# Turning attention sums by transposes, with the two halves added afterwards by ScalarE and VectorE

**Profile.** The page is one execution under the profiler, slowest core; times in us unless marked ns, Lnnn a source line. Parts: engine busy times, 40 slices in busy tenths (PEclk is TensorE's granted clock), DMA queues, the critical chain, the costliest instruction groups (busy, mean ns, idle before and its releaser), DMA issues.

```text
span 3823.2 us, 51772 instructions
## 1 busy us (share of the span) xinstructions
PE 3534.7 (92%) x15304; PEld 2593.3 (68%) x15304; DVE 3175.5 (83%) x5295; ACT 2790.2 (73%) x5185; POOL 2869.2 (75%) x2244
## 2 busy tenths in 40 slices
PE   6999999999999989999899999999999998999963
PEld 5666666666677767776677767777767776777632
DVE  6999688995899869997799968999689986999742
ACT  5777777876777868777677777877777786787720
POOL 2989768885788848888488876888678884888800
PEclk9999999999999999999999999999999999999976
DMA  4000120002222241222322222222422223122266
GB/s 129 6 12 15 45 67 23 23 20 81 77 72 72 67 124 46 68 72 77 119 72 72 70 87 86 66 70 69 123 76 72 72 67 102 50 67 70 80 217 225
DMA packets 267978, 289.63 MB, mean 76 GB/s; under 512 B 144048, under 2 KB 144560, under 8 KB 267696
## 3 DMA queue, kind: packets, MB, share of 16 engines
q1 hardware_dynamic: 267696, 286.31, 24.7%
HBM read 168.82 MB, written 100.66 MB: 70 GB/s over the span
## 4 chain that ended last, share of the span: by engine, by line
PE 47%; DVE 26%; issue 14%; POOL 5%; ACT 4%; DMA 3%; SPq 1%; ACTq 0%; POOLq 0%; DVEq 0%
DVE total_bank L725 14%; PE score_bank L904 6%; PE sum_bank L1023 6%; PE score_bank L906 6%; PE sum_bank L1017 6%; DVE tile_max L673 5%; POOL probs_low L435 5%; PE max_bank L839 5%; PE score_bank L869 4%; PE side_bank L869 3%; PE side_bank L958 3%; DVE total_bank L719 3%; DVE crow_max L748 2%; ACT probs_high L535 1%; ACT probs L532 1%
## 5 line engine op out<-in xcount | busy, mean ns | idle before, releaser
L435 POOL TENSOR_TENSOR probs_low<-probs,probs_high 128x512 fp32r<-128x512 f32 x2048 | 2628.2, 1308 | 374.7 <-PE sum_bank L1023 260.0
L532 ACT ACTIVATE probs<-score_bank 128x512 f32<-128x512 f32 x2048 | 1234.9, 603 | 528.8 <-PE score_bank L906 373.4
L673 DVE TENSOR_REDUCE tile_max<-max_bank 128x1 f32<-128x512 f32 x1920 | 1291.9, 683 | 200.5 <-PE max_bank L839 173.7
L725 DVE TENSOR_TENSOR total_bank<-total_bank,probs 128x512 f32<-128x512 f32 x1856 | 1281.5, 690 | 75.8 <-ACT probs L532 49.8
L535 ACT ACTIVATE probs_high<-score_bank 128x512 fp32r<-128x512 f32 x2048 | 1232.6, 602 | 0.0
L1023 PE MATMUL sum_bank<-probs_low,values 128*128 128x512 f32 x2048 | 852.4, 416 | 27.8 <-POOL probs_low L435 18.3
L904 PE MATMUL score_bank<-queries,keys_high 128*128 128x512 f32 x2048 | 844.2, 412 | 18.5 <-ACT probs_high L535 6.4
L839 PE MATMUL max_bank<-keys_high,search_q 128*128 128x512 f32 x1792 | 791.7, 442 | 55.5 <-DVE tile_max L673 54.6
L1017 PE MATMUL sum_bank<-probs_high,values 128*128 128x512 f32 x2048 | 816.4, 399 | 1.9 <-ACT sums_t L507 1.8
L906 PE MATMUL score_bank<-queries_shift,keys_low 128*128 128x512 f32 x2048 | 813.7, 397 | 0.0
L1023 PEld LDWEIGHTS sum_bank<-probs_low,values 128*128 128x128 f32 x2048 | 384.5, 188 | 253.0 <-POOL probs_low L435 184.0
(11 more groups left out here) (158 smaller groups left out, 3326.4 us busy)
## 6 DMA issues: line engine op xcount, KB each, us to landing
x_in<-in_x SPq DMA_DIRECT2D x64, 1024.0 KB, 5.7
resid<-in_x SPq DMA_DIRECT2D x56, 1024.0 KB, 5.7
out<-resid SPq DMA_DIRECT2D x56, 1024.0 KB, 4.9
search_q<-queries SPq DMA_DIRECT2D x64, 256.0 KB, 2.7
lat_scratch<-parts SPq DMA_DIRECT2D x128, 128.0 KB, 2.6
side_split<-lat_scratch SPq DMA_DIRECT2D x120, 128.0 KB, 3.0
mix_scratch<-parts SPq DMA_DIRECT2D x120, 128.0 KB, 2.7
side_split<-mix_scratch SPq DMA_DIRECT2D x96, 128.0 KB, 3.0
```

The costliest lines, as they stand in the source:

```text
L435: nc.gpsimd.tensor_tensor(probs_low[:, t % NL, :], probs[:, t % NE, :], raw(probs_high[:, t % NE, :]), ALU.subtract).then_inc(probs_low_re ...
L532: nc.scalar.activation(probs[:, t % NE, :], score_bank[t % 2][:, :], ACT.Exp).then_inc(probs_ready, 1)
L673: nc.vector.reduce_max(out, searched[:, :], AX.X).then_inc(max_taken, 1)
L725: nc.vector.tensor_tensor(total[:, :] if t == KEYTILES - 1 else total_bank[:, :], total_bank[:, :], probs[:, t % NE, :], ALU.add).then_inc ...
```

**Timings so far.**

| what | value |
|---|---|
| median of 3 runs | 3832.22 us (3829.38 to 3833.48) |
| the profiled execution | 3824.95 us, its span 3823.2 us |
| TensorE matmuls busy | 3534.7 us (92%) |
| VectorE busy | 3175.5 us (83%) |
| ScalarE busy | 2790.2 us (73%) |
| GpSimd busy | 2869.2 us (75%) |
| mean granted clock of TensorE | 0.971 |
| chain that ended last | PE 47%, DVE 26%, issue 14%, POOL 5%, ACT 4% |
| VectorE normalize multiply (L736), 128x256 | 64 times, mean 425 ns |
| VectorE multiply-add of the concept side (L758), 128x64 | 240 times, mean 278 ns |
| VectorE reciprocal (L732) | 64 times, mean 175 ns |
| ScalarE copy of 128x512 (L507) / of 128x256 (L516) | 599 ns / 422 ns |

**Computes.**

```python
th = conv1x1(x, w_theta); ph = conv1x1(x, w_phi); g = conv1x1(x, w_g)   # 64 channels, 4096 pixels
lat = softmax(th^T ph) g                                                # self attention, 4096 x 4096
sa_out = gamma_sa * conv1x1(lat, w_o) + x
enc = conv1x1(sa_out, w_theta)
lat2 = softmax(enc^T concepts) concepts                                 # 256 concepts
out = gamma_moca * conv1x1(lat2, w_o) + sa_out
```

**Modification.**

`turn` no longer folds. Each 128-query piece of the sums is turned whole by a transpose into 128 columns of `side_bank[1]`, the two halves side by side, and the ones product goes to `side_bank[0]`. The reciprocal becomes a step of its own (`invert`, tile 6). ScalarE writes the first half times the reciprocal (`scale_lat`, after tile 8, four copies), and VectorE adds the second half times the reciprocal (`normalize`, tile 9, four instructions). The splitting of the result into high and low parts moves two tiles later, and TensorE waits for `clat_ready` and `inv_ready` where the banks are now shared. At the end of a batch the same steps follow each other without tiles between them.

```diff
+            def scale_lat(b, j):                          # ScalarE
+                kb = b * BLOCKS + j
+                turned = side_bank[1][:, :].rearrange("p (s h c) -> p s h c", s=SUBS, h=2)
+                act.wait_ge(inv_ready, kb + 1)
+                if b > 0:
+                    act.wait_ge(mix_low, kb - BLOCKS + 1 + FIRST)
+                for s in range(SUBS):
+                    last = nc.scalar.activation(kept(j)[:, s, :], turned[:, s, 0, :], ACT.Copy, scale=inv[:, s:s + 1])
+                last.then_inc(lat_scaled, 1)
...
+                    if t == ACT_SCALE and not first:
+                        scale_lat(b, j - 1)
...
+            def invert(b, j):                             # VectorE
+                kb = b * BLOCKS + j
+                dve.wait_ge(sums_turned, kb + 1 + FIRST)
+                nc.vector.reciprocal(inv[:, :], side_bank[0][:, 0:SUBS]).then_inc(inv_ready, 1)
+
             def normalize(b, j):
                 kb = b * BLOCKS + j
-                turned = side_bank[1][:, 0:SUBS * (LATENT + 1)].rearrange("p (s c) -> p s c", s=SUBS)
-                dve.wait_ge(sums_turned, kb + 1 + FIRST)
-                nc.vector.reciprocal(inv[:, :], turned[:, :, LATENT]).then_inc(inv_ready, 1)
-                dve.wait_ge(inv_ready, kb + 1)
-                if not (isinstance(b, int) and b == 0):
-                    dve.wait_ge(mix_low, kb - BLOCKS + 1 + FIRST)
-                nc.vector.tensor_tensor(kept(j), turned[:, :, 0:LATENT],
-                                        inv[:, :].unsqueeze(2).to_broadcast([PART, SUBS, LATENT]), ALU.mult)\
-                    .then_inc(lat_ready, 1)
+                turned = side_bank[1][:, :].rearrange("p (s h c) -> p s h c", s=SUBS, h=2)
+                dve.wait_ge(lat_scaled, kb + 1)
+                for s in range(SUBS):
+                    last = nc.vector.scalar_tensor_tensor(kept(j)[:, s, :], turned[:, s, 1, :], inv[:, s:s + 1],
+                                                          kept(j)[:, s, :], ALU.mult, ALU.add)
+                last.then_inc(lat_ready, 1)
...
                     if t == DVE_TURN and not first:
+                        invert(b, j - 1)
+                    if t == DVE_TURN + 3 and not first:
                         normalize(b, j - 1)
...
-                at = s * (LATENT + 1)                     # TensorE, turn
-                mm(side_bank[1][:, at:at + LATENT], sums_t[:, s * PART:(s + 1) * PART], fold[:, :],
-                   start=True, stop=True)
-                last = mm(side_bank[1][:, at + LATENT:at + LATENT + 1], total[:, s * PART:(s + 1) * PART],
+                nc.tensor.transpose(side_bank[1][:, s * PART:(s + 1) * PART], sums_t[:, s * PART:(s + 1) * PART],
+                                    ident[:, :])
+                last = mm(side_bank[0][:, s:s + 1], total[:, s * PART:(s + 1) * PART],
                           ones[:, :], start=True, stop=True)
...
+                        if side >= 1 and PE_TURN[t] == 0:
+                            pe.wait_ge(clat_ready, kb - BLOCKS + FIRST)
...
                         if PE_CONCEPT[t] == "enc":
+                            pe.wait_ge(inv_ready, kb)
                             pe.wait_ge(clat_ready, kb - BLOCKS + FIRST)
...
-ACT_LAT, POOL_LAT = 10, 8
+ACT_SCALE, ACT_LAT, POOL_LAT = 8, 12, 10
```

More of the change, by code:

```diff
@@ L159, in attention_kernel @@
         sums_copied, sums_turned = sem("sums_copied"), sem("sums_turned")
-        inv_ready, lat_ready = sem("inv_ready"), sem("lat_ready")
+        inv_ready, lat_scaled, lat_ready = sem("inv_ready"), sem("lat_scaled"), sem("lat_ready")
         lat_high, lat_low = sem("lat_high"), sem("lat_low")
@@ L485, in project @@
                     copy_sums(b - 1, BLOCKS - 1)
+                    scale_lat(b - 1, BLOCKS - 1)
                     lat_high_step(b - 1, BLOCKS - 1)
@@ L599, in finish @@
                 copy_sums(b, BLOCKS - 1)
+                scale_lat(b, BLOCKS - 1)
                 lat_high_step(b, BLOCKS - 1)
@@ L698, in project @@
                 elif not (isinstance(b, int) and b == 0):
+                    invert(b - 1, BLOCKS - 1)
                     normalize(b - 1, BLOCKS - 1)
@@ L809, in finish @@
             def finish(b):
+                invert(b, BLOCKS - 1)
                 normalize(b, BLOCKS - 1)
@@ L1042, in finish @@
             def finish(b):
-                if not isinstance(b, int) or b > 1:
+                if b >= 1:
+                    pe.wait_ge(clat_ready, BLOCKS * b + FIRST)
+                if b > 1:
                     pe.wait_ge(resid_added, KTILES * BLOCKS * (b - 1) + FIRST)
```

**Predicted.** It took VectorE to bound each block's first half and TensorE the second, with boundary chains exposed. 3832 + 20 (VectorE) + 7 (boundaries) = 3859 us; it predicted 3857 us, range 3836 to 3878.

**Outcome.** The kernel now needs 2.2% more time.

The changed kernel takes 3910.84 us (median of 4 runs, 3910.32 to 3917.69), the kernel before 3830.8 us in the runs beside it: a ratio of 1.0215, 95% interval 1.0198 to 1.0233. The prediction was 3857 us with a range of 3836 to 3878.

The account below looks back on a forecast made before the run.

Parts of the forecast that it names:

- ScalarE runs two tiles ahead and has idle time, so most is absorbed.: ScalarE inside a batch: four small copies, about 0.28 us each, 1.1 us per block, mostly hidden in its idle time.
- the 20 us: VectorE's saturated first half of a block: multiply-adds replacing the multiply add 0.35 us net, times 56 blocks.
- TensorE's saving: TensorE's turn: transposes replacing folds save 0.5 to 0.7 us per block, counted as nothing because TensorE has slack there.
- the 27 us of the forecast's sum: Whole kernel: 20 us for VectorE inside batches plus 7 us at the boundaries, added to 3832 us.
- the chain: Between batches: reciprocal, four ScalarE copies, four VectorE steps; about 1.5 us longer, minus 0.5 us, 7 us over 7 boundaries.
- The other side: TensorE paces the turn's tiles: 0.6 us saved times 56 blocks, less the boundaries, about 3806 us; chance of faster 0.15.

**Why the prediction was wrong.**

**The main cause: two waits in queues that serve all tiles.** Nearly all of the 80 us (3830.8 to 3910.84) is not work but the places of two steps. ScalarE's four scaling copies stand after tile 8, 0.96 us before VectorE has the reciprocal, and hold up the exponentials of all later tiles. And ScalarE's copy of the high part of the normalized block moved behind the enc step's two copies and tile 12, so GpSimd, which asks for it after its tile 10, stands 1.71 us and comes late with the low probabilities of tile 11. With the scaling copies one tile later and GpSimd's part two tiles later, all arithmetic unchanged, the kernel took 3837.82 us: 73 of the 80 us had gone. The kernel before, with nothing but the split into high and low parts two tiles later, took 3879.73 us, 48 us slower than it was. The Trainium skill, in "Trainium Architecture — The Big Picture", says that each engine has its own instruction stream and that the streams meet only through semaphores; the trace agrees where ScalarE waited 0.96 us for VectorE's reciprocal. That the waiting copies also held up what stood behind them in the stream is what this trace shows: the scores of tile 9 were complete at 1525.68 us and their exponential, behind the copies, started at 1527.07.

**The step that failed: "ScalarE runs two tiles ahead and has idle time, so most is absorbed."** The prediction priced ScalarE's part as 1.1 us of work against a mean load of 73%, and did not ask what the copies wait for. To be ahead was the harm: ScalarE had finished tile 8 at 1525.31 us (1524.72 and 0.59) and VectorE's reciprocal, after tile 6, started at 1526.07. The copies themselves hold ScalarE for 0.80 us (1526.27 to 1527.07; the estimate was 1.1), and without the wait they cost little: in batches 2 to 7 a block inside the batch takes 48.8 us with them, and 48.7 in the old kernel when its GpSimd does not wait either. With the wait still there and GpSimd's removed, the kernel took 3888.81 us, 51 us more than without either.

**The step that was missing: the last line of the diff.** It puts the split into high and low parts two tiles later on both engines, and the prediction had no term for that. The distance between the two numbers stayed the same, but ScalarE has the enc copies at its tile 11 and GpSimd has nothing there. The timeline of before showed GpSimd idle for 0.75 us ahead of this very step, so there was no slack to give. With the scaling copies one tile later and GpSimd's step left where the change put it, the kernel took 3879.5 us, 42 us more than without either wait.

**VectorE's added work: the size was right, the 20 us did not appear.** The reciprocal and the multiply held VectorE 0.55 us before (1488.30 to 1488.85). After, the reciprocal holds it 0.09 us (1526.07 to 1526.16) and the four multiply-adds 0.77 us (1531.26 to 1532.03): 0.31 us more, where 0.35 was forecast. The term said that this lengthens each of 56 blocks, 20 us in all. In the changed kernel with both waits removed such a block takes 48.8 us in batches 2 to 7; in the old kernel without waits inside its batches it takes 48.7, and the six batches differ by 5.6 us. VectorE was busy for 19.86 us of the 20 that were read, but TensorE for 19.81 of the same 20, so this row does not show which of the two set the pace, nor that TensorE had slack there. The 5.6 us are a net figure: no run had VectorE's added work without TensorE's saving, and how far the two cancel stays open.

**What is left of the arithmetic.** The fair partner for the changed kernel without waits (3837.82 us) is the old one with both parts of the split after tile 12 (3815.3 us): 22.5 us, or 18 when each is set against the kernel before in the runs beside it (6.1 us slower and 11.9 us faster). That this lies near the 27 us of the forecast's sum is luck, for it stands elsewhere. By the one trace of each, batch 1 holds 15 us of it: six of its blocks take 51.4, 51.3, 51.3, 51.3, 51.3 and 47.9 us, against 48.3, 48.3, 51.2, 48.4, 48.3 and 44.9 us. The longer ones are those in which one addition of VectorE takes 2.93 us instead of 1.7 (below). Such additions stand in batches 0 and 1 of every trace and nowhere else. The changed arithmetic is not needed for more of them: the old kernel with nothing but its split two tiles later has five in batch 1, where the kernel before has one. What sets their number was not tried and stays open.

**TensorE's saving and the boundaries.** One turn step, a piece's transpose and its ones product, holds TensorE for 0.26 us (1521.27 to 1521.53) instead of 0.36; the trace has 256 transposes where it had 512 fold matmuls. By tile 7 TensorE is 0.30 us ahead, half of what was estimated. The forecast counted nothing for it. With both waits removed the blocks were not shorter for it, but whether it went into slack or paid for a part of VectorE's work is not shown. "TensorE: Matmul & The Clock Gate" of the Trainium skill, Part 4, puts a 128x128 transpose at about 275 ns in a kernel; this trace has 272 ns (median, for float32). The fold matmul before had 273 ns, so the gain is not in the duration but in the hold: the next matmul starts 0.11 us after the transpose and started 0.16 us after the fold pair. Between batches, the wait for the normalized block grew from 5.1 to 14.9 us in 7 places, 1.4 us each; 1.5 was forecast for the chain. Yet with the two waits inside the batches removed it was still 14.9 us, and the intervals with a boundary were only 1.1 us longer in all than before, where 7 were forecast. What took the rest back was not separated.

**The other side** that the prediction named, TensorE pacing the turn's tiles and the time falling to about 3806 us, did not occur: no kernel with the transposes was faster than the kernel before.

**What to carry to other kernels.**

A step added to a queue that also serves every tile costs first what it waits for, then what it does. Look in the timeline at when its input is written and when the engine arrives: an engine that runs ahead arrives too early. When two queues hand a value over, shift the taker by as much as the giver, counted in time and with the other steps between them, not in tile numbers. Here the same work took 3911 or 3838 us by two numbers, and the old kernel was 12 us faster with both of its steps later and no wait between them inside a batch.

**Not expected of the hardware.**

The first addition of each block, with both operands in SBUF, takes far longer than the others, which read one operand from PSUM. In the changed kernel (minimum, median, maximum in ns):

```profile
L734 DVE TENSOR_TENSOR total_bank<-probs x64: 1339/1583/2947, 93.9 to 3673.3; 128x512 f32<-128x512 f32 x64
L740 DVE TENSOR_TENSOR total_bank<-total_bank,probs x1856: 662/689/700, 96.0 to 3715.2; 128x512 f32<-128x512 f32 x186
```

It has mostly two durations, 1.58 and 2.93 us, and the step between them, 1.35 us, is about one of GpSimd's subtractions (1.30 us). With both waits removed from the changed kernel, GpSimd was at work without a break when one of the long ones started, and its run ended 0.55 us before the addition did. VectorE's row, then GpSimd's:

```profile
615.07 2.94 DVE L734 TENSOR_TENSOR total_bank<-probs 128x512 f32<-128x512 f32 x1
...
612.42 5.04 POOL L435 TENSOR_TENSOR probs_low<-probs,probs_high 128x512 fp32r<-128x512 f32 x4
```

But GpSimd was at work without a break around a short one of the same kernel too, so its being busy does not tell them apart. There its next subtraction came out long, 1.73 us instead of 1.30:

```profile
1132.24 1.58 DVE L734 TENSOR_TENSOR total_bank<-probs 128x512 f32<-128x512 f32 x1
...
1133.23 1.73 POOL L435 TENSOR_TENSOR probs_low<-probs,probs_high 128x512 fp32r<-128x512 f32 x1
```

The page "SBUF — State Buffer" of the Trainium skill, section "SBUF: two separate sides", says that VectorE with two SBUF inputs and GpSimd take a shared port pair by an exclusive lock for a whole instruction. The rows fit that: in the short case the addition ended inside GpSimd's next subtraction, which was stretched, and in the long case two subtractions of normal length ran first. What decides between the two is not shown; no run here took GpSimd away from beside the addition.
